# One GpSimd product for two rounds' states, and five GpSimd inflows in 32 rounds

## What was changed

GpSimd's product takes two rounds at once: one instruction of 128 x 1600 elements on two neighbouring states, waiting for the second one's scan. C's rows come in pairs into three slots. The last GpSimd product holds a single round, and VectorE makes the product of round 255, as before. GpSimd makes the inflows of rounds 5, 11, 19, 25 and 31 of every 32, five rounds ahead of their scan, VectorE those of the other 11 odd rounds; B's rows for GpSimd have two slots. The ten states become one tensor, and the third C pair lies where the first weights were.

```diff
-C_SLOTS, B_SLOTS = 4, 1
-POOL_EVERY, POOL_AT = 8, 7
+PAIR = 2
+C_PAIRS, B_SLOTS = 3, 2
+POOL_AT = (5, 11, 19, 25, 31)
...
-POOL_AHEAD = 3
+POOL_AHEAD = 5
...
 def on_pool(i):
-    return i % POOL_EVERY == POOL_AT
+    return i % N in POOL_AT
...
-        states = [sb(f"states{r}", [P, W], scope=mixer) for r in range(RING)]
-        c_row = [sb(f"c_row{r}", [P, TQ], scope=mixer) for r in range(C_SLOTS)]
+        states_ring = sb("states", [P, RING, CP, TQ], scope=mixer)
+        states = [states_ring[:, r, :, :].rearrange("p c t -> p (c t)") for r in range(RING)]
+        c_pair = [sb(f"c_pair{r}", [P, PAIR, TQ], scope=mixer)[:] for r in range(C_PAIRS - 1)] + [last_c_pair]
...
+            def load_c_pair(m):
+                d, q, _, n = place(PAIR * m)
+                r = m % C_PAIRS
+                if m >= C_PAIRS:
+
+                    sp.wait_ge(product_ready, m - C_PAIRS + 1)
+                sp.dma_start(c_pair[r], rows_dram[d][1, n:n + PAIR, chunk(q)].partition_broadcast(P)
+                             ).then_inc(c_pair_in[r], 16)
...
-            def state_times_c(i):
-                pool.wait_ge(c_row_in[i % C_SLOTS], 16 * (i // C_SLOTS + 1))
-                pool.wait_ge(scan_done, i + 1)
-                st = states[i % RING][:].rearrange("p (c t) -> p c t", c=CP)
-                nc.gpsimd.tensor_tensor(st, st, c_row[i % C_SLOTS][:].unsqueeze(1).broadcast_to([P, CP, TQ]),
-                                        ALU.mult).then_inc(product_ready, 1)
+            def states_times_c(m):
+                i, rounds = PAIR * m, min(PAIR, STEPS - 1 - PAIR * m)
+                pool.wait_ge(c_pair_in[m % C_PAIRS], 16 * (m // C_PAIRS + 1))
+                pool.wait_ge(scan_done, i + rounds)
+                st = states_ring[:, i % RING:i % RING + rounds, :, :]
+                c = c_pair[m % C_PAIRS][:, 0:rounds, :].unsqueeze(2).broadcast_to([P, rounds, CP, TQ])
+                nc.gpsimd.tensor_tensor(st, st, c, ALU.mult).then_inc(product_ready, 1)
...
-            for i in range(STEPS - 1):
-                if on_pool(i + POOL_AHEAD) and i + POOL_AHEAD < STEPS:
-                    pool_inflow(i + POOL_AHEAD)
-                state_times_c(i)
+            for m in range(STEPS // PAIR):
+                if PAIR * m + POOL_AHEAD < STEPS and on_pool(PAIR * m + POOL_AHEAD):
+                    pool_inflow(PAIR * m + POOL_AHEAD)
+                states_times_c(m)
...
-                    pe.wait_ge(product_ready, i + 1)
+                    pe.wait_ge(product_ready, i // PAIR + 1)
```

More of the change, by code:

```diff
@@ L250, in decoder_layer @@
         row_sel = sb("row_sel", [96, N], BF16, scope=mixing)
[L251 to L254, removed]
+        wx_size, y_size = CT * (R + 2 * N), BQ * CP * P
+        first_w = sb("first_w", [P, PAIR * TQ + y_size], scope=mixing)
+        wx_sb = [first_w[:, d * wx_size:(d + 1) * wx_size].rearrange("p (c e) -> p c e", c=CT) for d in range(DIRS)]
+        wdt_sb = [first_w[2 * N:2 * N + R, DIRS * wx_size + d * DI:DIRS * wx_size + (d + 1) * DI] for d in range(DIRS)]
+        last_c_pair = first_w[:, 0:PAIR * TQ].rearrange("p (n t) -> p n t", n=PAIR)
+        y_tok = first_w[0:L, PAIR * TQ:PAIR * TQ + y_size]
         diag_d = [sb(f"diag_d{d}", [P, CT, P], scope=mixing) for d in range(DIRS)]
@@ L475, in decoder_layer @@
         rows_stored = sem("rows_stored")
-        c_row_in = [sem(f"c_row_in{r}") for r in range(C_SLOTS)]
+        c_pair_in = [sem(f"c_pair_in{r}") for r in range(C_PAIRS)]
         b_row_in = [sem(f"b_row_in{r}") for r in range(B_SLOTS)]
@@ L605, in _ @@
             for d in range(DIRS):
-                sp.dma_start(wx_sb[d][:], wxT[d].rearrange("(c p) e -> p c e", p=P)).then_inc(mixw_in, 16)
+                sp.dma_start(wx_sb[d], wxT[d].rearrange("(c p) e -> p c e", p=P)).then_inc(mixw_in, 16)
                 sp.dma_start(wdt_sb[d], wdtT[d]).then_inc(mixw_in, 16)
@@ L620, in load_row @@
                              .partition_broadcast(P)).then_inc(signal, 16)
+            def load_c_pair(m):
[5 more added lines that the diff above has]
+                             ).then_inc(c_pair_in[r], 16)
             def load_b_row(i):
-                slot = i // POOL_EVERY % B_SLOTS
+                slot = (POOL_STEPS[i] - 1) % B_SLOTS
                 load_row(b_row[slot], b_row_in[slot], 0, i)
@@ L630, in _ @@
             sp.wait_ge(soft_ready, DIRS * CT)
-            load_b_row(POOL_AT)
+            pool_rounds = [i for i in range(STEPS) if on_pool(i)]
+            for i in pool_rounds[:B_SLOTS]:
+                load_b_row(i)
             for i in range(STEPS):
[L633 to L642, removed]
+                if i % PAIR == 0:
+                    load_c_pair(i // PAIR)
+                turn = POOL_STEPS[i]
+                if on_pool(i) and B_SLOTS <= turn < len(pool_rounds):
+                    sp.wait_ge(pool_inflow_ready, turn - B_SLOTS + 1)
+                    load_b_row(pool_rounds[turn])
             job_result(sp, ("mix", DIRS - 1, B // 2 - 1))
@@ L758, in pool_inflow @@
                 d, q, cp, _ = place(i)
-                turn = i // POOL_EVERY
+                turn = POOL_STEPS[i] - 1
                 pool.wait_ge(b_row_in[turn % B_SLOTS], 16 * (turn // B_SLOTS + 1))
@@ L763, in pool_inflow @@
                     pool.wait_ge(y_summed, i - RING + 1)
-                nc.gpsimd.tensor_tensor(states[i % RING][:].rearrange("p (c t) -> p c t", c=CP),
+                nc.gpsimd.tensor_tensor(states[i % RING].rearrange("p (c t) -> p c t", c=CP),
                                         dtu[d][:, cp * CP:(cp + 1) * CP, chunk(q)],
@@ L1468, in _ @@
                 if i < STEPS and on_dve(i):
-                    for j in range(i + 1, min(i + POOL_EVERY, STEPS)):
+                    for j in range(i + 1, STEPS):
                         if on_dve(j):
@@ L1986, in inflow @@
                     dve.wait_ge(y_summed, i - RING + 1)
-                nc.vector.tensor_tensor(states[i % RING][:].rearrange("p (c t) -> p c t", c=CP),
+                nc.vector.tensor_tensor(states[i % RING].rearrange("p (c t) -> p c t", c=CP),
                                         dtu[d][:, cp * CP:(cp + 1) * CP, chunk(q)],
@@ L1992, in recur @@
             def recur(i):
-                st = states[i % RING][:]
+                st = states[i % RING]
                 if turned_in(i):
@@ L2043, in _ @@
             last = STEPS - 1
-            dve.wait_ge(c_row_in[last % C_SLOTS], 16 * (last // C_SLOTS + 1))
+            m = last // PAIR
+            dve.wait_ge(c_pair_in[m % C_PAIRS], 16 * (m // C_PAIRS + 1))
             dve.wait_ge(scan_done, STEPS)
-            st = states[last % RING][:].rearrange("p (c t) -> p c t", c=CP)
-            nc.vector.tensor_tensor(st, st, c_row[last % C_SLOTS][:].unsqueeze(1).broadcast_to([P, CP, TQ]), ALU.mult
+            st = states[last % RING].rearrange("p (c t) -> p c t", c=CP)
+            nc.vector.tensor_tensor(st, st, c_pair[m % C_PAIRS][:, last % PAIR, :].unsqueeze(1).broadcast_to([P, CP, TQ]), ALU.mult
                                     ).then_inc(last_product, 1)
```

## The computation

```python
def step(h, ins):
    dt_t, B_t, C_t, u_t = ins
    dA = jnp.exp(dt_t[..., None] * A)
    h = dA * h + (dt_t * u_t)[..., None] * B_t[:, None, :]
    y = jnp.einsum('bdn,bn->bd', h, C_t)
    return (h, y)
```

## Where the time went without the edit

| | |
|---|---|
| Time, median of 3 runs | 1038.88 us (1038.87 to 1043.97) |
| Profiled execution | 1040.73 us, span 1039.0 us |
| VectorE busy | 879.6 us (85%) |
| GpSimd busy | 678.0 us (65%) |
| TensorE busy | 866.4 us (83%) |
| ScalarE busy | 817.6 us (79%) |
| 140 to 560 us: VectorE and GpSimd busy | 60.00 of every 60 us, each |
| 140 to 560 us: ScalarE busy | 55.30 to 56.71 of every 60 us |
| GpSimd products, 255 | 475.0 us, 1965 ns each |
| GpSimd inflows, 32 | 63.4 us, 1981 ns each |
| VectorE scans, 256 | 464.6 us, 1809 to 1820 ns each |
| VectorE inflows, 96 | 93.7 us, 976 ns each |
| A row of C, 200 KB | 3.1 us from issue to landing |

### Profiler output for the unedited kernel

The page is one execution under the profiler, slowest core; times in us unless marked ns, Lnnn a source line. Parts: engine busy times, 40 slices in busy tenths (PEclk is TensorE's granted clock), DMA queues, the critical chain, the costliest instruction groups (busy, mean ns, idle before and its releaser), DMA issues.

```text
span 1039.0 us, 19633 instructions
## 1 busy us (share of the span) xinstructions
PE 866.4 (83%) x7068; PEld 721.9 (69%) x7068; DVE 879.6 (85%) x1082; ACT 817.6 (79%) x1804; POOL 678.0 (65%) x432
## 2 busy tenths in 40 slices
PE   5997776867877878778787899888888899999995
PEld 3544665766767767667776566667777679999995
DVE  6899999999999999999999998857777764566663
ACT  3899999999999999999999892356667654677773
POOL 2001999999999999999999994574211016344422
PEclk9987799999999999999999899979999979999998
DMA  6001334444544443333444441430000008999963
GB/s 202 9 8 40 104 111 112 111 112 111 113 112 112 111 112 112 112 112 112 112 111 112 105 111 32 143 111 16 16 16 2 2 2 274 371 359 361 362 176 57
DMA packets 88184, 124.24 MB, mean 120 GB/s; under 512 B 11243, under 2 KB 81128, under 8 KB 88072
## 3 DMA queue, kind: packets, MB, share of 16 engines
q1 hardware_dynamic: 83976, 116.83, 38.5%
q0 software_dynamic: 4112, 6.16, 3.0%
HBM read 116.73 MB, written 7.86 MB: 120 GB/s over the span
## 4 chain that ended last, share of the span: by engine, by line
PE 39%; DVE 31%; issue 14%; ACT 10%; DMA 3%; DVEq 0%; POOLq 0%; POOL 0%; ACTq 0%
DVE states L2009 20%; PE ps L1291 11%; DVE states L1987 5%; PE ps L1796 5%; PE ps L1274 4%; PE ps L1433 3%; PE ps L1427 3%; PE ps L1583 3%; DMA sums<-y_tile,token_of 2%; PE ps L1379 2%; PE ps L1570 2%; ACT xT L1062 2%; PE ps L1599 1%; ACT probs L1157 1%; PE ps L1284 1%
## 5 line engine op out<-in xcount | busy, mean ns | idle before, releaser
L773 POOL TENSOR_TENSOR states<-states,c_row 128x800 f32<-128x800 f32 x255 | 475.0, 1965 | 86.6 <-DVE states L2009 86.6
L1427 PE MATMUL ps<-ident,states 128*100 128x128 f32 x1792 | 229.0, 276 | 7.1 <-ACT wdt_or_y L1045 7.1
L2009 DVE TENSOR_TENSOR_SCAN states<-sb_decay,ps 128x800 f32<-128x800 f32 x128 | 233.0, 1820 | 1.8 <-ACT sb_decay L1070 1.1
L2009 DVE TENSOR_TENSOR_SCAN states<-ps,states 128x800 f32<-128x800 f32 x128 | 231.6, 1809 | 1.1 <-ACT ps L1070 1.1
L1062 ACT ACTIVATE xT<-xn_tok,xT 100x256 f32<-100x256 f32 x512 | 216.6, 494 | 1.5 <-PE ps L1379 1.4
L1427 PEld LDWEIGHTS ps<-ident,states 128*100 128x100 f32 x1792 | 201.0, 130 | 13.9 <-ACT wdt_or_y L1045 8.3
L1379 PE MATMUL ps<-ident,xT 100*128 100x100 f32 x1024 | 117.7, 260 | 105.4 <-DVE states L2009 100.0
L1379 PEld LDWEIGHTS ps<-ident,xT 100*128 100x128 f32 x1024 | 98.3, 147 | 139.4 <-issue 116.0
L1070 ACT ACTIVATE ps<-dt,neg_a 128x396 f32<-128x396 f32 x256 | 141.2, 583 | 33.3 <-DVE states L2009 32.3
L1070 ACT ACTIVATE sb_decay<-dt,neg_a 128x396 f32<-128x396 f32 x256 | 144.7, 613 | 4.9 <-DVE states L2009 4.9
L1157 ACT ACTIVATE probs<-ps,neg_max 100x361 f32<-100x361 f32 x128 | 70.8, 561 | 43.5 <-DVE neg_max L2141 43.5
(11 more groups left out here) (280 smaller groups left out, 1652.4 us busy)
## 6 DMA issues: line engine op xcount, KB each, us to landing
c_row<-rows SPq DMA_DIRECT2D x256, 200.0 KB, 3.1
w_tile<-in_w SPq DMA_DIRECT2D x40, 1024.0 KB, 12.2
b_row<-rows SPq DMA_DIRECT2D x32, 200.0 KB, 3.1
ctx<-in_ctxT SPq DMA_DIRECT2D x8, 361.0 KB, 3.7
win<-in_winT SPq DMA_DIRECT2D x2, 1024.0 KB, 10.7
shared_raw<-in_w SPq DMA_DIRECT2D x2, 1024.0 KB, 6.0
wout<-in_woutT SPq DMA_DIRECT2D x2, 512.0 KB, 6.3
side_sums<-blank_rows SPq DMA_DIRECT2D x8, 128.0 KB
```

Of the source, the lines that this page charges most:

```text
L773: nc.gpsimd.tensor_tensor(st, st, c_row[i % C_SLOTS][:].unsqueeze(1).broadcast_to([P, CP, TQ]), ALU.mult).then_inc(product_ready, 1)
L1427: mm = nc.tensor.matmul(y_at(b, j), states[i % RING][:, at:at + L], ident[:], start=(n == 0 and b % 2 == 0 and j == 0), stop=(n == N - 1), ...
L2009: nc.vector.tensor_tensor_scan(st, rates, inflows, 0.0, ALU.mult, ALU.add).then_inc(scan_done, 1)
```

## Timing with the edit

New time over old: 1.006, so slower.

The changed kernel took 1046.44 us (median of 9 runs, 1040.37 to 1051.92) against 1040.42 us before (9 runs, 1038.54 to 1043.97): a ratio of 1.006, 95% interval 1.0041 to 1.008. It is slower; the forecast was 1033 us and the range ended at 1042 us.

What follows compares the result with a forecast made beforehand. VectorE and GpSimd, balanced at about 66.6 us per 32 rounds, bound the recurrence. VectorE saves 7.0 us; GpSimd saves 19, pays 14.9 and gains nearly 2 more; both end 6 to 7 us earlier: 1033 us, range 1029 to 1042.

Steps and rivals of the forecast that it cites:

- A pair was forecast at 3.55 us: GpSimd's product of 1600 elements in the recurrence: about 3.55 us instead of 3.70, 19 us saved over 127 pairs.
- the fixed part of a GpSimd instruction: GpSimd's cost per product beside its elements: estimated at 0.20 us, plus 2.12 ns an element, from subtractions on that engine.
- VectorE's saving of 7.0 us: In the recurrence VectorE makes 11 inflows of 32 rounds instead of 12: 8 x 0.87 = 7.0 us less.
- Both engines end 6 to 7 us earlier: VectorE and GpSimd end the recurrence 6 to 7 us earlier, and what follows the mixer moves with them.
- two engines that were busy without a break: In the recurrence, about 99 to 634 us, GpSimd and VectorE never wait, each needing about 66.6 us for 32 rounds.
- ten states and three C pairs leave room: In the recurrence pairs hand states over later, but these buffers were said to have room for it.
- a growing lag: In the recurrence, a lag growing under two nearly equal rates can cost a microsecond or two.
- its one way to end slower: A GpSimd pair costs two singles, 3.70 us: some 13 us more, 1052 us; slower by over 0.5% had chance 0.15.

## Review

### Why the prediction was wrong

**The main cause.** The change moved one of VectorE's inflows from round 5 to GpSimd, and thereby reordered TensorE. VectorE makes each of its own inflows from a row product, a matmul by which TensorE spreads a row of B over the partitions, and in TensorE's program the row product for VectorE's next own inflow comes right after an own one. Before, rounds 5 and 9 followed each other (7 was GpSimd's), so the product for 9 was made at step 5, ahead of the point where TensorE, which sums five rounds behind, waits at the turn to a new segment until ScalarE has copied out the old segment's sums. After, rounds 7 and 9 follow each other, and the product for 9 came behind that wait and two sums. VectorE stood still at all seven turns, 10.6 us in all, against 1.0 us for row products before. With nothing but this row product moved ahead of the wait, the changed kernel took 1034.13 us, a ratio of 0.9943 to the kernel before, where the change as made had 1.006: 1.2%, some 12 us.

**What was right.**
- A pair was forecast at 3.55 us and took 3.55 us. That the fixed part of a GpSimd instruction is saved once per pair could be read from two groups of other shapes.
- VectorE's saving of 7.0 us (eight inflows at 0.88 us) is there.
- "Both engines end 6 to 7 us earlier" is nearly what the kernel does once the row product is ahead: VectorE's last scan ends 7.0 us earlier (626.57 against 633.56 us), GpSimd's last product 4.6 us (630.88 against 635.44 us), VectorE's last gate product starts 6.3 us earlier (634.78 against 641.11 us), and the time of 1034.13 us lies near the 1033 us forecast. The change as made did neither.

**What failed: the step from engine budgets to the end of the stage.** The prediction added up two engines that were busy without a break and said of the rest that ten states and three C pairs leave room, and that a growing lag might cost a microsecond or two. It looked for the danger in buffers, in the lateness of pairs and in a pair's cost: its one way to end slower was a pair that costs 3.70 us. Pairs alone, with the old four inflows, made VectorE wait 0.9 us for row products. The danger was TensorE's program order, which follows from which rounds are VectorE's, and which the sum left out: VectorE's 7.0 us saved stood against 9.0 us more of waits (13.1 against 4.1 us). The prediction read no row at a turn, where TensorE already waited 1.2 us for ScalarE seven times.

**What was not thought of: the clock.** Without the inflow of round 5, VectorE finishes round 4's scan 0.9 us sooner beside ScalarE's fixed pace, so TensorE comes to the turn sooner and waits 2.08, not 1.19 us; with round 5 given back to VectorE, and round 7 to GpSimd in its place, it was 1.18 us again. At the first turn its granted clock then fell to 0.50, that is from 2.4 to 1.2 GHz, and eight sums took 1.95, not 1.08 us. With the wait filled by five spare matmuls the clock stayed at 1.00 at every turn, and VectorE's 10.6 us fell to 3.3 us (1037.16 us). So 7.3 us went with the low clock, but only because the row product stood behind the sums that it slowed. The low clock was no novelty of the change: the kernel before had 0.51 to 0.72 behind four of its seven turns and waited 1.0 us for row products, and the changed kernel with the row product ahead had 0.52 or 0.72 behind six and waited for none. The Trainium skill, TensorE: Matmul & The Clock Gate, Part 1, says that the gate gives half or full rate by how busy the array has been of late. The traces agree: 0.50 behind a wait of 2.08 us, 1.00 with that wait mostly filled; but one turn with the same 2.08 us wait stayed at 1.00, so the wait's length alone doesn't tell.

**A smaller miss at the end.** VectorE's very last product (round 255) took 2.62 us before and 3.70 us after, since it runs beside GpSimd's last products, which are longer now:

```profile
636.16 3.70 DVE L2061 TENSOR_TENSOR states<-states,c_pair 128x800 f32<-128x800 f32 x1
```

```profile
633.61 5.40 POOL L787 TENSOR_TENSOR states<-states,c_pair 128x1600 f32<-128x1600 f32 x2
```

The GpSimd line holds its last pair and the single product behind it. VectorE's product ends 0.85 us after GpSimd is done (639.86 against 639.01 us). So it did in the kernel before and in three of the other four traces, 0.84 to 0.86 us behind GpSimd's end, whether it was recorded with 2.62, 3.69, 5.05 or 6.34 us. With pairs and only four inflows it came in between GpSimd's last pair, which ended at 632.71 us, and the single product: it took 1.34 us, and the single product, which took 1.87 us in the changed kernel, took 2.63 us:

```profile
632.22 1.34 DVE L2061 TENSOR_TENSOR states<-states,c_pair 128x800 f32<-128x800 f32 x1
...
632.67 2.63 POOL L787 TENSOR_TENSOR states<-states,c_pair 128x800 f32<-128x800 f32 x1
```

The Trainium skill, SBUF — State Buffer, section "SBUF: two separate sides", says that a VectorE instruction with two SBUF inputs and a GpSimd instruction that reads SBUF exclude each other for the whole instruction. These lengths agree with it; why VectorE came in between the two only in that one trace is open.

**What stays open.** The recurrence of the traced execution ended 2.6 us later, the median is 6.0 us higher. The other 3 us were not located: the runs of the changed kernel lie between 1040.4 and 1051.9 us, and one of them was traced. Whether two slow scatter-adds of GpSimd at the end of the traced execution (3.69 and 3.61 us, not about 1.6 us) belong to the change is open too: the end of the span was some 4 us shorter in the two traces of kernels with four GpSimd inflows in 32 rounds than in the four of kernels with five, one execution each. It doesn't decide between slower and faster, since the changed kernel with the row product moved ahead had the long end in its trace as well and is faster by its median. Pairs alone measured 1.0024 (1.0000 to 1.0048), so whether pairing by itself costs a microsecond or two, or nothing, was not settled either.

### What to carry to other kernels

Before moving work off an engine, list what the other engines' program order derives from the old split: here a prefetch was issued "after the last own inflow", and moving one inflow pushed it behind an unrelated wait. Read a row at each irregular place (the turn of a segment, the end), not only the steady state; two engines in balance have no slack to absorb a wait that comes seven times. And put what the critical engine needs next ahead of any wait in an in-order queue: this alone turned 1.006 into 0.9943.

### What the runs showed of the hardware that was not expected

TensorE's granted clock fell to half behind waits of only 1.2 to 2.1 us: in the kernel before, too, eight sums took 1.08 us behind one wait of 1.19 us and 1.48 us behind the next one of the same length. Five spare matmuls of 1.3 us in all in each wait kept it at 1.00 at every turn, and were worth more than they cost: 1037.16 us with them against 1046.44 us without, the two measured on different occasions, at ratios of 0.9972 and 1.006 to the kernel before.
